# Last-cell tiles normalised tile by tile inside the pipeline, and reciprocal spreads by ln and exp, in an FFN-attention-FFN kernel on 8 cores

## The edit

- `out` and `sum` of tiles 0 to 2 of the last cell are given places in the slots behind their own `node`, while later tiles are computed; tile 3 keeps its place behind the last slot. Tiles 0 to 2 are all transposed into the project bank, one after the other.
- The normalisation of x for attention moves from the attention block into ffn1, tile by tile, as the jobs `row_spread` (ScalarE) and `row` (VectorE, TensorE, ScalarE). Attention begins with `x_t` given.
- 1/sqrt(v + eps) is no longer a Sqrt on ScalarE and a reciprocal on VectorE, but Ln and then Exp with scale -0.5, both on ScalarE, from one table that is loaded once at the start of ffn1. The touches that loaded tables are gone.
- The filler matmuls on zeros are placed anew: 18 before the last `row`, 6 instead of 20 at the end of ffn1, none at the start of attention.

```diff
-SUM_AT = 10
+OUT_STEPS = {"out": 1, "out_spread": 4, "sum": 6, "row_spread": 9, "row": 12}
-FILL_TAIL = {"heads": 3, "node": 1, "out": 2}
-FILL_END = 20
+FILL_TAIL = {"heads": 3, "node": 1, "out": 2, "row": 18}
+FILL_END = 6
@@ schedule
-            at(out_at, "out", t + R - STAGES)
-            at(max(out_at + 1, 3 * (N + EXP_LAG) + SUM_AT), "sum", t + R - STAGES)
+            for step, (kind, later) in enumerate(OUT_STEPS.items()):
+                if fold or not kind.startswith("row"):
+                    at(out_at + step if r == R - 1 else 3 * position + NODE_AT + later, kind, r)
@@ ffn
-        out_banks = [score_bank[:, 0, :], score_bank[:, 1, :], project_bank[:, 0, :], neg_bank[:, 0, :]]
+        out_banks = [project_bank[:, 0, :]] * (R - 1) + [neg_bank[:, 0, :]]
@@ ffn, TensorE
-                    pe.wait_ge(max_done, 2 * N)
-                    pe.wait_ge(neg_placed, N)
-                    pe.wait_ge(*read["project"])
+                    if i < R - 1:
+                        claim("project", out_gained, i + 1)
+                    else:
+                        pe.wait_ge(neg_placed, N)
+                elif kind == "row":
+                    claim("project", sh.x_t_ready, i + 1)
+                    pe.wait_ge(sh.row_normed, i + 1)
+                    pe.transpose(project[:, i * P:(i + 1) * P], sh.tokens[:, i, :], sh.ident[:, :])\
+                        .then_inc(sh.row_turned, 1)
@@ ffn, ScalarE
-                elif kind == "out":
+                elif kind == "out_spread":
                     act.wait_ge(moments_done, i + 2)
-                    act.activation(spread_x[:, i * CS:(i + 1) * CS], moments[:, i * CS:(i + 1) * CS, 1], ACT.Sqrt,
-                                   bias=sh.eps[:, 1:2]).then_inc(spread_done, 1)
-            if fold is None:
-                act.activation(sh.touched[:, :], sh.eps[:, 0:1], ACT.Sqrt)
+                    act.activation(log_spread[:, i:i + 1], moments[:, i, 1:2], ACT.Ln, bias=sh.eps[:, 1:2])\
+                        .then_inc(spread_done, 1)
+                    act.wait_ge(spread_done, i + 2)
+                    act.activation(inv_spread[:, i:i + 1], log_spread[:, i:i + 1], ACT.Exp, scale=-0.5)\
+                        .then_inc(inv_spread_done, 1)
+                elif kind == "row_spread":
+                    act.wait_ge(sh.row_moments_done, i + 1)
+                    act.activation(sh.row_log[:, i:i + 1], sh.row_moments[:, i, 1:2], ACT.Ln, bias=sh.eps[:, 0:1])\
+                        .then_inc(sh.row_log_done, 1)
+                    act.wait_ge(sh.row_log_done, i + 1)
+                    act.activation(sh.row_inv[:, i:i + 1], sh.row_log[:, i:i + 1], ACT.Exp, scale=-0.5)\
+                        .then_inc(sh.row_inv_done, 1)
+                elif kind == "row":
+                    act.wait_ge(sh.row_turned, i + 1)
+                    act.activation(sh.x_t[:, i * P:(i + 1) * P], project[:, i * P:(i + 1) * P], ACT.Copy)\
+                        .then_inc(sh.x_t_ready, 1)
+            if fold is not None:
+                act.preload_act_table_set("natural_log_exp_and_others")
-            act.activation(sh.touched[:, :], sh.eps[:, 0:1], ACT.Exp)
@@ ffn, VectorE
+                elif kind == "row":
+                    dve.wait_ge(sh.row_inv_done, i + 1)
+                    dve.tensor_scalar(sh.tokens[:, i, :], sh.x[:, i, :], sh.row_moments[:, i, 0:1],
+                                      sh.row_inv[:, i:i + 1], ALU.subtract, ALU.mult).then_inc(sh.row_normed, 1)
@@ attention: taken out
-            fill(pe, sh, turn_bank[0], FILL_NORM)
-            for c in range(CH):
-                pe.wait_ge(normed, c + 1)
-                mm = pe.transpose(score_pair[0][:, 0, c * P:(c + 1) * P], tokens[:, c, :], ident[:, :])
-            mm.then_inc(turned_in, 1)
-            pe.wait_ge(x_ready, 1)
+            pe.wait_ge(sh.x_t_ready, CH)
-            act.activation(sh.touched[:, :], sh.eps[:, 0:1], ACT.Sqrt)
-            act.activation(spread[:, :], moments[:, :, 1], ACT.Sqrt, bias=sh.eps[:, 0:1]).then_inc(spread_done, 1)
-            act.activation(x_t[:, :], score_pair[0][:, 0, :], ACT.Copy).then_inc(x_ready, 1)
-            act.activation(sh.touched[:, :], sh.eps[:, 0:1], ACT.Exp)
-            dve.reciprocal(inv_spread[:, :], spread[:, :]).then_inc(inv_spread_done, 1)
-            for c in range(CH):
-                dve.tensor_scalar(tokens[:, c, :], sh.x[:, c, :], moments[:, c, 0:1], inv_spread[:, c:c + 1],
-                                  ALU.subtract, ALU.mult).then_inc(normed, 1)
```

More of the change, by code:

```diff
@@ L150, in __init__ @@
         self.neg_parts = sb("neg_parts", [P, 4, P], BF16)
-        self.touched = sb("touched", [P, 1])
         self.row_stats = sb("row_stats", [P, CH, 6])
@@ L159, in __init__ @@
         self.ident_ready, self.consts_ready = sem("ident_ready"), sem("consts_ready")
+        self.tokens = sb("tokens", [P, CH, P])
+        self.row_log, self.row_inv = sb("row_log", [P, CH]), sb("row_inv", [P, CH])
+        self.x_t = sb("x_t", [P, S])
         self.row_stats_done, self.row_moments_done = sem("row_stats_done"), sem("row_moments_done")
+        self.row_log_done, self.row_inv_done, self.row_normed, self.row_turned, self.x_t_ready = (
+            sem(n) for n in ("row_log_done", "row_inv_done", "row_normed", "row_turned", "x_t_ready"))
 class Fold:
@@ L235, in schedule @@
 def schedule(fold):
-    end = N + EXP_LAG + 10
+    end = N + EXP_LAG + 12
     jobs = [[[], [], []] for _ in range(end)]
@@ L275, in schedule @@
         else:
+            r = t + R - STAGES
             out_at = max(3 * position + NODE_AT + 1, 3 * (N + EXP_LAG) + OUT_AT)
-            at(out_at, "out", t + R - STAGES)
-            at(max(out_at + 1, 3 * (N + EXP_LAG) + SUM_AT), "sum", t + R - STAGES)
+            for step, (kind, later) in enumerate(OUT_STEPS.items()):
+                if fold or not kind.startswith("row"):
+                    at(out_at + step if r == R - 1 else 3 * position + NODE_AT + later, kind, r)
     for c in range(CELLS):
@@ L314, in ffn @@
         moments = sb("moments", [P, CH, 2])
-        spread_x = sb("spread_x", [P, CH])
+        log_spread = sb("log_spread", [P, CH])
         inv_spread = sb("inv_spread", [P, CH])
@@ L458, in job @@
             def job(kind, i):
-                if x_out is None and kind in FILL_TAIL and i == (R - 1 if kind == "out" else STAGES - 1):
+                if x_out is None and kind in FILL_TAIL and i == (R - 1 if kind in ("out", "row") else STAGES - 1):
                     fill(pe, sh, spare, FILL_TAIL[kind])
@@ L638, in job @@
                         .then_inc(v_ready, 1)
-                elif kind == "out":
+                elif kind == "out_spread":
                     act.wait_ge(moments_done, i + 2)
-                    act.activation(spread_x[:, i * CS:(i + 1) * CS], moments[:, i * CS:(i + 1) * CS, 1], ACT.Sqrt,
-                                   bias=sh.eps[:, 1:2]).then_inc(spread_done, 1)
-            if fold is None:
-                act.activation(sh.touched[:, :], sh.eps[:, 0:1], ACT.Sqrt)
+                    act.activation(log_spread[:, i:i + 1], moments[:, i, 1:2], ACT.Ln, bias=sh.eps[:, 1:2])\
[16 more added lines that the diff above has]
+                act.preload_act_table_set("natural_log_exp_and_others")
             act.wait_ge(moments_done, 1)
-            act.activation(spread_x[:, :], moments[:, :, 1], ACT.Sqrt, bias=sh.eps[:, 0:1]).then_inc(spread_done, 1)
+            act.activation(log_spread[:, :], moments[:, :, 1], ACT.Ln, bias=sh.eps[:, 0:1]).then_inc(spread_done, 1)
+            act.wait_ge(spread_done, 1)
+            act.activation(inv_spread[:, :], log_spread[:, :], ACT.Exp, scale=-0.5).then_inc(inv_spread_done, 1)
             act.wait_ge(in_turned, CH)
             act.activation(nodes[:, 0, :], mix_bank[:, 0, :], ACT.Copy).then_inc(in_ready, 1)
-            act.activation(sh.touched[:, :], sh.eps[:, 0:1], ACT.Exp)
             job("k", 0)
@@ L745, in out_sum @@
                 mine = range(i * CS, (i + 1) * CS)
-                dve.wait_ge(spread_done, i + 2)
-                dve.reciprocal(inv_spread[:, i * CS:(i + 1) * CS], spread_x[:, i * CS:(i + 1) * CS])\
-                    .then_inc(inv_spread_done, 1)
                 dve.wait_ge(inv_spread_done, i + 2)
@@ L781, in _ @@
             last.then_inc(moments_done, 1)
-            dve.wait_ge(spread_done, 1)
-            dve.reciprocal(inv_spread[:, :], spread_x[:, :]).then_inc(inv_spread_done, 1)
             dve.wait_ge(inv_spread_done, 1)
@@ L992, in attention @@
         causal = sb("causal", [P, P], BF16)
[L993 to L997, removed]
+        x_t = sh.x_t
         q_raw, k_raw, q_swap, k_swap, q_cos, k_cos = (
@@ L1015, in attention @@
         consts, tables_ready, causal_zeroed = sem("consts"), sem("tables_ready"), sem("causal_zeroed")
-        spread_done = sem("spread_done")
-        inv_spread_done, normed, turned_in, x_ready = (
```

(13 more changed lines are left out.)

## What the kernel has to compute

```python
# _layernorm(x): (x - mean) / sqrt(var + 1e-5); inside _ffn it ends with gain and offset, eps 1e-6
x = x + 0.5 * _ffn(_layernorm(x))     # L0_attn_x is (8, 512, 128)
x = x + _attention(_layernorm(x))     # 16 heads of 64, rotary, causal
x = x + 0.5 * _ffn(_layernorm(x))     # same FFN weights
# _ffn, six cells, each attention with 8 heads of 16 and no mask:
for c in range(6):
    nsrc = min(c + 1, 5); snode = c - nsrc
    q = ew[c, 0] * (nodes[c - 1]            @ We[eq] + be[eq])
    k = ew[c, 1] * (nodes[snode]            @ We[ek] + be[ek])
    v = ew[c, 2] * (nodes[snode + nsrc//2]  @ We[ev] + be[ev])
    nodes[c] = act_w[c] * _mha(q, k, v, Wq[c], Wk[c], Wv[c], Wo[c]) + q
return (nodes[5] - mu) * rsqrt(var + 1e-6) * ln_g + ln_b
```

## Where the time went without the edit

| what | value |
|---|---|
| time, median of 3 runs | 625.28 us |
| the profiled execution: own time / span | 623.46 us / 621.9 us |
| spans of the 8 cores | 612.3 to 621.9 us |
| PE busy | 557.7 us (90%) |
| ACT busy | 454.4 us (73%) |
| DVE busy | 412.2 us (66%) |
| POOL busy | 192.3 us (31%) |
| chain that ended last, engine share | PE 31%, DVE 2%, ACT 2% |

### Profiler output for the unedited kernel

How to read it: one execution, slowest core, us unless ns; L and a number is a source line. 1 busy time by engine, 2 the same in 40 slices (tenths; PEclk the granted TensorE clock), 3 DMA queues, 4 the chain that set the end, 5 groups by cost and what they waited for, 6 DMA issues and landing times. The chain is left out here.

```text
span 621.9 us, 22344 instructions; the slowest of 8 cores (612.3 to 621.9 us)
## 1 busy us (share of the span) xinstructions
PE 557.7 (90%) x6626; PEld 387.4 (62%) x6626; DVE 412.2 (66%) x898; ACT 454.4 (73%) x1052; POOL 192.3 (31%) x554
## 2 busy tenths in 40 slices
PE   5799979999999998796999888899889999999994
PEld 3467757777777766334555654466667677767663
DVE  4377756777767764648887852377657767677763
ACT  2267668989899988364557654188879999899884
POOL 6242232423324221055344200242422424243210
PEclk9789998999999999998999999899999999999997
DMA  4635450221514110011111000541411503141100
GB/s 94 83 82 107 160 137 18 51 54 28 77 25 76 23 29 2 2 51 44 45 35 48 21 2 1 76 79 26 72 24 26 77 21 78 29 79 29 24 6 19
DMA packets 57041, 30.44 MB, mean 49 GB/s; under 512 B 43744, under 2 KB 54112, under 8 KB 56800
## 3 DMA queue, kind: packets, MB, share of 16 engines
q1 hardware_dynamic: 55200, 28.62, 22.9%
q10 hardware_dynamic: 1728, 0.39, 0.7%
HBM read 6.18 MB, written 0.26 MB: 10 GB/s over the span
## 5 line engine op out<-in xcount | busy, mean ns | idle before, releaser
L688 DVE TENSOR_REDUCE ffn_neg_max<-ffn_score 128x1 f32<-128x512 f32 x384 | 247.8, 686 | 104.7 <-PE ffn_score L424 103.6
L595 ACT ACTIVATE ffn_probs<-ffn_shifted 128x512 f32<-128x512 f32 x384 | 228.9, 596 | 16.8 <-PE ffn_shifted L440 11.4
L440 PE MATMUL ffn_shifted<-queries,keys 128*128 128x128 bf16 x1536 | 148.7, 219 | 2.8 <-ACT queries L603 2.5
L424 PE MATMUL ffn_score<-keys,queries 96*128 96x512 bf16 x384 | 138.8, 384 | 13.6 <-DVE ffn_neg_max L688 8.7
L440 PEld LDWEIGHTS ffn_shifted<-queries,keys 128*128 128x128 bf16 x1536 | 106.5, 97 | 41.5 <-issue 18.4
L830 POOL TENSOR_TENSOR neg_parts<-ffn_neg_max,zero 128x2 bf16<-128x2 f32 x192 | 37.4, 195 | 253.4 <-DVE ffn_neg_max L688 250.6
L453 PE MATMUL ffn_mix<-ffn_probs,values 128*32 128x128 f32 x3072 | 104.6, 277 | 2.9 <-ACT ffn_mixed L610 1.2
L453 PEld LDWEIGHTS ffn_mix<-ffn_probs,values 128*32 128x32 f32 x3072 | 80.0, 110 | 15.1 <-issue 9.0
L603 ACT ACTIVATE queries<-ffn_neg 32x256 bf16<-32x256 f32 x192 | 72.4, 377 | 5.7 <-PE ffn_neg L431 0.8
L424 PEld LDWEIGHTS ffn_score<-keys,queries 96*128 96x128 bf16 x384 | 37.8, 98 | 35.3 <-issue 22.9
L833 POOL TENSOR_TENSOR neg_parts<-ffn_neg_max,neg_parts 128x2 bf16<-128x2 f32 x192 | 37.4, 195 | 27.6 <-POOL neg_parts L830 0.4
(11 more groups left out here) (152 smaller groups left out, 745.3 us busy)
## 6 DMA issues: line engine op xcount, KB each, us to landing
keys<-ffn_k_parts SPq DMA_DIRECT2D x72, 128.0 KB, 4.1
queries<-ffn_q_parts SPq DMA_DIRECT2D x276, 32.0 KB, 2.0
fold_given<-in_cells SPq DMA_DIRECT2D x6, 513.5 KB, 5.4
aw_weights<-in_attention_weights SPq DMA_DIRECT2D x1, 2048.0 KB, 10.7
a_q_swap<-a_q_raw SPq DMA_DIRECT2D x28, 64.0 KB, 2.0
a_k_swap<-a_k_raw SPq DMA_DIRECT2D x28, 64.0 KB, 2.0
aw_tables<-in_rope SPq DMA_DIRECT2D x1, 512.0 KB, 11.6
queries<-ffn_q_parts ACTq DMA_DIRECT2D x12, 32.0 KB, 5.2
```

What stands on the lines that cost most here:

```text
L424: pe.matmul(score_bank[:, item % SCORE_BANKS, :], queries[t % R][0:TERM_ROWS, h, q * P:(q + 1) * P], keys[c % 2][0:TERM_ROWS, h, :], start ...
L440: mm = pe.matmul(shifted_bank[:, k, at * RB:(at + 1) * RB], keys[t // R % 2][:, h, j * P:(j + 1) * P], queries[t % R][:, h, :], start=True ...
L595: act.activation(probs[g % CHAIN][:, h, j:j + count, :].rearrange("p j q -> p (j q)"), shifted_bank[:, k, :], ACT.Exp).then_inc(exp_done, 1)
L688: dve.tensor_reduce(neg_max[n % 4][:, k:k + 1], score_bank[:, item % SCORE_BANKS, :], AX.X, ALU.max, negate=True).then_inc(max_done, 1)
```

## Timing with the edit

New time over old: 1.0042, so close to no change.

The changed kernel takes 626.08 us, the median of 20 runs, against 624.08 us for 20 runs of the kernel before. The ratio is 1.0042 with a 95% interval of 1.0024 to 1.0060: slightly slower, clear of noise. The ratio compares only the runs in which no die was slowed by a lower clock, so it isn't exactly the ratio of the medians. The profiled execution took 624.96 us, with a span of 623.4 us on its slowest core.

The account below looks back on a forecast made before the run. TensorE was taken to bound the slots, and a chain of small dependent operations the seam of ffn1 and attention. Gains of 3.0, 1.0 and 0.4 us (4.4) less 2.0 gave net 2.4 us: 622.9 us, range 619.5 to 626.0 us.

Parts of the forecast that it names:

- the seams: Start of ffn1, seam of ffn1 and attention, end of ffn2: together 4.4 us taken away.
- the slots: Inserted jobs push back maxima: 0.35 us for each of two to three jobs, three tiles, two FFNs; 2.0 us given back.
- the start: Start of ffn1: the 1.3 us table load at 7.24 us leaves, some hidden under TensorE's folding; 1.0 us gained.
- The seam between ffn1 and attention: Last tile's transpose to attention's first projection, 9.8 us: projection at about 262.1 us, 3.0 us earlier.
- The end of ffn2: End of ffn2: the table load no longer holds up the last tile's heads copy; 0.4 us gained.
- The way to the slower side: In the slots: 12 inserted jobs each stall some 1.0 us, kernel about 631 us; no chance of its own given.

## Review

### Why the prediction was wrong

It said that the kernel would get 2.4 us faster, because 4.4 us leave the seams and 2.0 us go into the slots. It became slower by 0.42%, 2.0 us between the medians. Two steps failed: where the tiles lie was put at nothing and cost some 5.3 us, and the start was put at 1.0 us and gave about 0.2.

The main cause is one that the prediction doesn't have: the change moved the tiles that the small copies write and read off a 256-byte boundary. Dropping the 4-byte tile that the removed touches had written took the query and key tiles from 0 to 224 bytes past such a boundary, and the sizes of the new tiles took the part tiles to 32. With unused pads that restore the old distances, and nothing else altered, the changed kernel takes 622.04 us, 0.9957 of before (0.9925 to 0.9988). With one unused 32-byte pad and none of the change, the kernel before takes 630.64 us, 1.0094 of before; with 64 bytes 629.74 us; with 256 bytes 625.44 us, the same as before within its interval. So the moved tiles cost 0.85%, some 5.3 us (3 to 7.6 us by the intervals), and the rest of the change gives about 2.7 us (0.7 to 4.7 us). A boundary of 128 bytes would fit these runs as well, as no shift between 64 and 256 bytes was run.

The Trainium skill, "DMA: Bandwidth & Descriptors", section "How a descriptor splits into AXI transactions", says that the DMA's transactions start on 256-byte boundaries, and that a piece which starts elsewhere is fetched from the boundary below it. By an estimate from that page a query piece of 256 bytes (128 values in bf16) would be one transaction when aligned and two when not. The runs fit a boundary of 256 bytes, as 32 and 64 bytes were slow and 256 was not; no trace shows transactions. By an estimate from the page's count of beats 64 bytes would be worse than 32, and there the runs show no such order (24.7% and 25.0% of queue time).

How the slower copies become time: the first scores of each FFN wait for the query parts, 3.8 us together before and 6.9 us after in the median of the cores. That is 3.1 us of the 5.3. The work of the engines isn't slower: with the 32-byte pad VectorE was busy for 409.2 us (412.2 before), ScalarE for 453.8 us (454.4), GpSimd for 191.7 us (192.3).

The other part goes with TensorE's clock. Around the first of these waits the granted clock fell to 0.5 on 3 of 8 cores before and on all 8 after, and the first cell takes 37.6 us on a core without that and 40 to 44 us with it. Averaged over the cores and the compared runs the granted clock was 0.984 in three kernels with the tiles on the boundary (before, the changed kernel with pads, the 256-byte move) and 0.978 in the three with the tiles off it (changed, 32 bytes, 64 bytes). As an estimate from these two figures, 0.006 of 620 us is 3.7 us, the most that this can cost. With the 3.1 us of waits that makes 6.8 us, and a core's span, averaged in the same way, was 5.6 us longer in the changed kernel than with the pads (621.4 and 615.8 us), and 6.7 us longer with the 32-byte pad than before (624.8 and 618.1 us). That the longer waits are what lowers the clock is argued and not shown by a run of its own. The slowest core of before had the low clock already, so how much of this the slowest core pays stays open.

Point by point:

- The seam between ffn1 and attention was to shrink by 3.0 us, through the earlier statistics of the last tile, the table load that goes and the work left for one tile only. It shrank from 9.79 to 7.04 us, 2.75 us, and the mask made on GpSimd is its last wait, as said. Right.
- The start was to gain 1.0 us, as the table load leaves ScalarE's path. This step failed in its size. The load did go, but TensorE starts only when the first cell's weights have landed, at 7.5 us before and 8.1 us after on the slowest cores, and folds them for 2.5 us before it transposes the normalised input. For that input it had waited 0 to 0.7 us before the change, not at all on four cores. So the stretch from the folding to the first projection went from 5.2 to 5.0 us in the median, and with the tiles realigned the first scores start at 25.8 us, as before; in the changed kernel they start at 26.9 us, as the slow copies delay them and the weights happened to land 0.5 us later in that profile. The idle time to look at was TensorE's, most of which the weights ended, and not ScalarE's.
- The end of ffn2 was to gain 0.4 us. The stretch behind the last maximum shrank by 1.0 us (13.9 to 12.9), that behind the last transpose not at all (4.28 and 4.32 us). How much of the 1.0 us is the load wasn't separated from the work that moved away.
- The slots were to cost 2.0 us in all, as many small delays of 0.35 us, less what falls behind the last slot. Two to three such jobs for three tiles and two FFNs are 4.2 to 6.3 us, and how much was taken off wasn't said. The last cells grew by 2.25 and 1.26 us, and the stretches behind them shrank by 0.76 and 0.96 us, part of which is the table load: 1.8 us net. The sum came out near, the picture was too even. The prediction spread VectorE's idle time over all maxima, 0.27 us each, where it is 1.62 us ahead of one pair and nothing ahead of the next. The statistics of a tile stand between the two pairs and push the next maxima back by nearly their whole length, 0.95 us out of 1.03, in each of the two tiles that are normalised inside the slots; tile 2's fall behind the last slot, and the sums and row jobs cost 0.4 us together.
- The way to the slower side that was named was every inserted job stalling by its whole length, 12 jobs of some 1.0 us, and about 631 us in all (12 us less the 4.4 us that the seams give would make some 633 us). It wasn't the one that came: only the statistics stall so.
- With the tiles realigned the kernel gained about 2.7 us against the 2.4 us predicted, and that is in part luck. The pieces that can be traced there, 2.75 us at the seam, about 0.2 us at the start and the slots' 1.8 us net, come to about 1 us; the rest is within the interval of that ratio and wasn't traced. The seam and the sum of the slots came as said, the start didn't, and the list of what a diff changes was short by one: where the tiles lie.

### What to carry to other kernels

When a change adds, drops or resizes any on-chip tile, even one that nothing of weight uses, compare the addresses of the tiles behind it that small copies touch, modulo 256 bytes, and pad them back before judging the change. Here that was worth about twice the gain the change was made for. The sign in a profile is a longer time to landing and a larger queue share at the same packets and bytes.

An engine's saved time at the start of a program counts only if the engine that starts last was waiting for it; and an operation run in order ahead of the one that feeds the bottleneck costs its length where the engine has no idle time just behind it (here 0.95 us for statistics of 1.03 us), while the sums and row jobs of the same tiles, in the slots that follow, cost 0.4 us together. An engine's idle time averaged over the run doesn't tell these two places apart.

### What the runs showed of the hardware

- Copies between on-chip tiles in pieces of 256 bytes and 1 KB: with source and destination on a 256-byte boundary the keys (128 KB) landed in 4.0 to 4.1 us and the first query parts in 5.0 to 5.2 us; 32 or 64 bytes past it (in the changed kernel 32 bytes for the source and 224 for the destination), in 4.6 to 4.7 and 5.8 to 6.0 us. The query copies issued one by one hardly differed: 2.0 us and 2.0 to 2.1 us. The hardware queue's share of time over the run was 22.3 to 22.9% and 24.7 to 25.4%. Which of the two sides matters wasn't separated.
- The granted clock after a short wait isn't certain. Around the wait of 1.1 to 1.3 us ahead of the first scores it fell to 0.5 (1.2 GHz) for 7 to 10 us on 3, 5, 5, 3 and 7 of 8 cores in the five profiles with tiles on the boundary (before, the changed kernel with pads, the 256-byte move, tiles 0 to 2 late in both FFNs, in ffn2 alone), and stayed at 1.00 (2.4 GHz) on the others. Around the wait of 2.0 to 2.7 us with shifted tiles it fell on all 8 cores in each of three profiles (the changed kernel, 32 bytes, 64 bytes). The two cases are shown on cores 7 and 1 of the kernel before, with the same program and the same wait of 1.3 us (columns: stretch, its us, PE busy with matmuls in brackets, granted clock, DMA share, GB/s):

```profile
core 7: us, PE busy (x), PEclk, DMA share, GB/s
20.00:24.00 4.00, 2.60 (x13) 1.00 1.19 126
24.00:28.00 4.00, 2.68 (x10) 0.61 0.14 26
28.00:32.00 4.00, 4.00 (x22) 0.50 0.63 133
32.00:36.00 4.00, 3.95 (x15) 0.61 0.09 27
```

```profile
core 1: us, PE busy (x), PEclk, DMA share, GB/s
20.00:24.00 4.00, 3.16 (x15) 1.00 1.20 128
24.00:28.00 4.00, 2.14 (x15) 1.00 0.25 33
28.00:32.00 4.00, 3.93 (x28) 1.00 0.44 61
32.00:36.00 4.00, 3.28 (x27) 1.00 0.53 144
```

Core 1 does 28 matmuls in the stretch in which core 7 does 22, with the engine full in both. Core 7 ends the run at 621.9 us and core 1 at 613.8 us.
